# ScalarE takes over table copies and three normalisations, VectorE the expert add, and the block sums split six rows of nine

## The diff under test

ScalarE copies the table from PSUM, each copy one tile behind the turned tile's copy. For normalisations 1, 2 and 3 VectorE makes the reciprocal and a shift of minus mean times reciprocal (`ln_scale`), and ScalarE applies both with one activation per tile (`ln_apply` there); VectorE still applies normalisation 0. The expert rows are added to x on VectorE, not on GpSimd. The batch normalisation of x is spread between the folds. The router logits are products with the node tile as the stationary operand, 16 columns per tile, of which VectorE adds two groups of 8, in place of raw logits, a copy and a second product. `SPLIT` goes from 4 to 6. The diff leaves out the removed declarations of `raw` and two semaphores.

```diff
@@ -85,7 +85,7 @@
 NB = 5
 NH = 3
-SPLIT = 4
+SPLIT = 6
 FOLD = 5
 FOLDS = TILES // FOLD
@@ -199,7 +199,7 @@
         gidx = [sb(f"gidx{b}", [P, GROUP], I32) for b in range(2)]
         wrs = sb("wrs", [HALF, KD, 2 * EXPERTS], F32R)
-        add_halves = sb("add_halves", [2 * EXPERTS, EXPERTS])
+        shift = sb("shift", [P, TILES])
 
 
@@ -881,11 +879,6 @@
                       allow_small_or_imprecise_dtypes=True).then_inc(edge_set, 1)
 
-            for f in range(FOLDS):
-                fs = slice(f * FOLD, (f + 1) * FOLD)
-                pool.wait_ge(y_in[f], 2 * LANDED)
-                pool.tensor_tensor(x[:, fs, :], x[:, fs, :], yg[:, fs, :], ALU.add).then_inc(y_added, 1)
-
             pool.tensor_copy(one_row[:], ones[:]).then_inc(edge_w_ready, 1)
             pool.wait_ge(node_w_in, 16 * 5)
@@ -1233,40 +1226,24 @@
                     ins.then_inc(bn_turned, 1)
 
-            def raw_logits(s):
-
-                at, n = STEPS[s]
-                w = n * P + n * P % 2
-                lo = (at + n) * P - w
-                pe.wait_ge(x_low, at + n)
-                if s >= 1:
-                    pe.wait_ge(raw_copied, s)
-                for h, m in ((0, 2 * EXPERTS), (1, EXPERTS)):
-                    for k in range(KD):
-                        ins = pe.matmul(bank[4][0:m, 0:w], wrs[:, k, 0:m], xTs[h][:, k, lo:lo + w], start=h == 0 and k == 0, stop=h == 1 and k == KD - 1)
-                ins.then_inc(raw_mm, 1)
-
-            def mix_logits(s):
-
-                at, n = STEPS[s]
-                pe.wait_ge(raw_copied, s + 1)
-                for q in range(n):
-                    ins = pe.matmul(bank[3][0:P, (at + q) * EXPERTS:(at + q + 1) * EXPERTS], raw[s % 2][:, q * P:(q + 1) * P], add_halves[:], start=True, stop=True)
+            def logits(f):
+
+                pe.wait_ge(x_low, (f + 1) * FOLD)
+                for t in range(f * FOLD, (f + 1) * FOLD):
+                    at, ts = t * 2 * EXPERTS, slice(t * P, (t + 1) * P)
+                    for h, m in ((0, 2 * EXPERTS), (1, EXPERTS)):
+                        for k in range(KD):
+                            ins = pe.matmul(bank[3][0:P, at:at + m], xTs[h][:, k, ts], wrs[:, k, 0:m], start=h == 0 and k == 0, stop=h == 1 and k == KD - 1)
                 ins.then_inc(mix_mm, 1)
 
-            todo = list(range(NS))
             for f in range(FOLDS + 2):
                 if f < FOLDS:
                     turn_back(f)
                 if 1 <= f <= FOLDS:
                     for t in range((f - 1) * FOLD, f * FOLD):
                         turn(2, t, x_low, 0)
-                while todo and sum(STEPS[todo[0]]) <= (f - 1) * FOLD:
-                    s = todo.pop(0)
-                    raw_logits(s)
-                    if s >= 1:
-                        mix_logits(s - 1)
-            mix_logits(NS - 1)
+                if f >= 2:
+                    logits(f - 2)
 
             def dense_layer(e, b, s, layer):
@@ -1335,11 +1312,24 @@
                 act.activation(rstd[:, f * FOLD:(f + 1) * FOLD], mv[:, f * FOLD:(f + 1) * FOLD, 1], ACT.Sqrt, bias=eps1[0:P, 0:1]).then_inc(ln_std, 1)
 
+            def ln_apply(k, f):
+
+                act.wait_ge(ln_scaled, (k - 1) * FOLDS + f + 1)
+                for t in range(f * FOLD, (f + 1) * FOLD):
+                    act.activation(xn[:, t, 0:D], x[:, t, :], ACT.Identity, bias=shift[:, t:t + 1], scale=rstd[:, t:t + 1]).then_inc(ln_tile, 1)
+
+            def turn_copy(k, t):
+                act.wait_ge(turned, k * TILES + t + 1)
+                dst = xT if k < 2 else xTs[0]
+                act.activation(dst[:, :, t * P:(t + 1) * P], turn_bank(k, t)[:, 0:KD * P].rearrange("p (k e) -> p k e", k=KD), ACT.Copy).then_inc(turned_copied, 1)
+
             def turn_copies(k, f):
                 for t in range(f * FOLD, (f + 1) * FOLD):
-                    act.wait_ge(turned, k * TILES + t + 1)
-                    dst = xT if k < 2 else xTs[0]
-                    act.activation(dst[:, :, t * P:(t + 1) * P], turn_bank(k, t)[:, 0:KD * P].rearrange("p (k e) -> p k e", k=KD), ACT.Copy).then_inc(turned_copied, 1)
+                    turn_copy(k, t)
+
+            def table_copy(t):
+                act.wait_ge(tab_mm, t + 1)
+                act.activation(tab[:, t, :], bank[2 + t % 2][0:P, 0:TAB], ACT.Copy).then_inc(tab_copied, 1)
 
 
@@ -1347,7 +1337,11 @@
                     ln_sqrt(0, f)
                 if f >= 1:
-                    turn_copies(0, f - 1)
+                    for t in range((f - 1) * FOLD, f * FOLD):
+                        turn_copy(0, t)
+                        if t >= 1:
+                            table_copy(t - 1)
+            table_copy(TILES - 1)
 
             act.wait_ge(vec_in, 32)
@@ -1362,10 +1356,13 @@
                 act.wait_ge(att_shift, f + 1)
                 act.activation(sm8[:, 1, fs, 0:HEADS], sm8[:, 0, fs, 0:HEADS], ACT.Exp).then_inc(att_exp, 1)
+                if f == 1:
+                    act.wait_ge(rbf_stored, 2 * 16 * len(RBF_PIECES))
+                if f >= 1:
+                    turn_copies(1, f - 1)
                 ln_sqrt(1, f)
-                if f == 0:
-                    act.wait_ge(rbf_stored, 2 * 16 * len(RBF_PIECES))
-                turn_copies(1, f)
+                ln_apply(1, f)
+            turn_copies(1, FOLDS - 1)
             act.wait_ge(gate_shift, 1)
             act.activation(sm8[:, 2, :, :], sm8[:, 1, :, :], ACT.Exp).then_inc(gate_exp, 1)
@@ -1418,6 +1415,7 @@
             for f in range(FOLDS):
                 ln_sqrt(2, f)
+                ln_apply(2, f)
 
             def edge_silu(c, b):
@@ -1556,26 +1554,22 @@
             act.activation(csc[:, 0, :], cmv[:, :, 1], ACT.Sqrt, bias=eps1[:, 0:1]).then_inc(bn_std, 1)
             act.wait_ge(bn_scale, 1)
-            for f in range(FOLDS):
+
+            def bn_apply(f):
                 for k in range(KD):
                     act.activation(xT[:, k, f * FOLD * P:(f + 1) * FOLD * P], xT[:, k, f * FOLD * P:(f + 1) * FOLD * P], ACT.Identity,
                                    bias=csc[:, 2, k:k + 1], scale=csc[:, 1, k:k + 1]).then_inc(bn_applied, 1)
-            def raw_copies(s):
-                at, n = STEPS[s]
-                m = n * P
-                act.wait_ge(raw_mm, s + 1)
-                if s >= 2:
-                    act.wait_ge(mix_mm, s - 1)
-                act.activation(raw[s % 2][:, 0:m], bank[4][0:2 * EXPERTS, m % 2:m % 2 + m], ACT.Copy).then_inc(raw_copied, 1)
-
-            todo = list(range(NS))
-            for f in range(FOLDS + 2):
-                if f < FOLDS:
-                    ln_sqrt(3, f)
-                if 1 <= f <= FOLDS:
+
+            for f in range(2):
+                bn_apply(f)
+            for f in range(FOLDS):
+                ln_sqrt(3, f)
+                ln_apply(3, f)
+                if f + 2 < FOLDS:
+                    bn_apply(f + 2)
+                if f >= 1:
                     turn_copies(2, f - 1)
-                while todo and sum(STEPS[todo[0]]) <= (f - 1) * FOLD:
-                    raw_copies(todo.pop(0))
+            turn_copies(2, FOLDS - 1)
             act.wait_ge(mix_shift, 1)
             act.activation(sm8[:, 1, :, :], sm8[:, 0, :, :], ACT.Exp).then_inc(mix_exp, 1)
@@ -1626,6 +1620,12 @@
                     ins = dve.bn_aggr(mv[:, t, :], stats[:, t, :])
                 ins.then_inc(ln_var, 1)
+
+            def ln_scale(k, f):
+                fs = slice(f * FOLD, (f + 1) * FOLD)
+                dve.wait_ge(ln_std, k * FOLDS + f + 1)
+                step(dve.reciprocal(rstd[:, fs], rstd[:, fs]))
+                dve.scalar_tensor_tensor(shift[:, fs], mv[:, fs, 0], -1.0, rstd[:, fs], ALU.mult, ALU.mult).then_inc(ln_scaled, 1)
 
             def ln_apply(k, f):
@@ -1649,19 +1649,12 @@
             ins.then_inc(waug_ready, 1)
 
-            def table_copies(f):
-                for t in range(f * FOLD, (f + 1) * FOLD):
-                    dve.wait_ge(tab_mm, t + 1)
-                    dve.tensor_copy(tab[:, t, :], bank[2 + t % 2][0:P, 0:TAB]).then_inc(tab_copied, 1)
-
-            for f in range(FOLDS + 2):
+            for f in range(FOLDS + 1):
                 if f < FOLDS:
                     dve.wait_ge(x_in[f], LANDED)
                     ln_stats(0, f)
-                if 1 <= f <= FOLDS:
+                if f >= 1:
                     ln_apply(0, f - 1)
-                if f >= 2:
-                    table_copies(f - 2)
 
 
@@ -1686,8 +1679,7 @@
             dve.tensor_copy(wrs[:, :, 0:EXPERTS], wr[:]).then_inc(wr_halved, 1)
             dve.wait_ge(wr_halved, 1)
-            dve.tensor_tensor(wrs[:, :, EXPERTS:2 * EXPERTS], wr[:], wrs[:, :, 0:EXPERTS].bitcast(F32), ALU.subtract)
-            dve.tensor_tensor(add_halves[:], ident[0:2 * EXPERTS, 0:EXPERTS], ident[0:2 * EXPERTS, EXPERTS:2 * EXPERTS], ALU.add).then_inc(wr_halved, 1)
+            dve.tensor_tensor(wrs[:, :, EXPERTS:2 * EXPERTS], wr[:], wrs[:, :, 0:EXPERTS].bitcast(F32), ALU.subtract).then_inc(wr_halved, 1)
 
```

(30 more changed lines are left out.)

## What the kernel has to compute

```python
edge_index = jnp.stack([src, dst])
x = x + _L0_gnn_ref(_layernorm(x), edge_index, ...)    # attention: softmax over 4 heads, first 3125 edges
x = x + _L0_ffn_ref(_layernorm(x)[None], ...)[0]       # top-1 of 8 experts, capacity 489, FF 1024
x = x + _L1_gnn_ref(_layernorm(x), edge_attr, ...)     # see below
x = x + _L1_ffn_ref(_layernorm(x)[None], ...)[0]       # 8 dense experts mixed by a softmax

def _L1_gnn_ref(x, rbf, ..., ei):
    row, col = ei
    filt = silu(rbf @ Wf1 + bf1) @ Wf2 + bf2
    agg = segment_sum(x[col] * filt, row, num_segments=3125)
    h = silu(agg @ Wu1 + bu1) @ Wu2 + bu2
    return x + (gamma * (h - mean(h, 0)) * rsqrt(var(h, 0) + 1e-5) + beta)

def _L1_ffn_ref(x, Wr, br, ...):
    w = softmax(mean(x, axis=0) @ Wr + br)             # leading axis is 1, so one row of weights per node
    ...                                                # three layers of 256x256 for each expert
    return einsum('bfed,fe->bfd', y, w)
```

## Baseline

| what | value |
|---|---|
| time, median of 3 runs | 1763.14 us (1761.89 to 1764.01) |
| the profiled execution, its own time | 1762.54 us |
| its span in the trace | 1760.8 us |
| busy: PE, DVE, ACT, POOL | 1421.0, 1162.9, 992.2, 627.6 us |
| table stage: x starts to load, last table copy begins on VectorE | 0, 55.53 us |
| five VectorE normalising tiles (L1635), the next five table copies' mean | 1.70 us, 0.43 us each |
| expert rows: first GpSimd add begins, first store of normalised nodes on the chain | 430.65, 460.23 us |
| block sums: first and last on the chain (L1185, L1198) | 1039.14, 1236.81 us |
| batch normalisation begins (L1561), dense experts begin (L569) | 1250.40, 1312.56 us |
| DMA in the stretch 1052 to 1086 us | 99% busy, 378 GB/s |

### Its profile

The page is one execution under the profiler, slowest core; times in us unless marked ns, Lnnn a source line. Parts: engine busy times, 40 slices in busy tenths (PEclk is TensorE's granted clock), DMA queues, the critical chain, the costliest instruction groups (busy, mean ns, idle before and its releaser), DMA issues.

```text
span 1760.8 us, 34245 instructions
## 1 busy us (share of the span) xinstructions
PE 1421.0 (81%) x9211; PEld 1290.5 (73%) x9211; DVE 1162.9 (66%) x2506; ACT 992.2 (56%) x1866; POOL 627.6 (36%) x577
## 2 busy tenths in 40 slices
PE   5233079995388888888888859999589999999998
PEld 3233069994388888888888848888467799999998
DVE  5866977876776767767667766666555555555555
ACT  1323056673377777777777724444436566666665
POOL 0470812224377777777777730000200100111100
PEclk9655579997699999999999979999769999999999
DMA  7850284363466666666666669885100000000002
GB/s 224 304 177 0 64 302 159 123 213 100 150 201 198 201 189 199 203 187 200 199 193 200 194 246 341 298 299 199 56 0 1 19 1 19 19 18 18 1 0 73
DMA packets 115744, 254.64 MB, mean 145 GB/s; under 512 B 26655, under 2 KB 63132, under 8 KB 109262
## 3 DMA queue, kind: packets, MB, share of 16 engines
q1 hardware_dynamic: 88960, 189.72, 33.9%
q0 software_dynamic: 26704, 63.96, 10.0%
HBM read 157.08 MB, written 98.21 MB: 145 GB/s over the span
## 4 chain that ended last, share of the span: by engine, by line
PE 63%; DVE 19%; issue 7%; ACT 5%; DMA 3%; POOL 1%; DVEq 1%; SPq 0%; ACTq 0%; POOLq 0%
PE psum L569 42%; PE psum L1185 6%; DVE msgs L1999 6%; PE psum L1114 2%; DVE xws L1984 2%; ACT eh L1491 2%; DVE stats L1624 2%; DVE xn L1635 2%; PE psum L1169 1%; DVE runs L1760 1%; PE psum L1168 1%; PE psum L1189 1%; PE psum L1188 1%; PE psum L970 1%; PE psum L981 1%
## 5 line engine op out<-in xcount | busy, mean ns | idle before, releaser
L933 POOL DMA_INDIRECT msg_d<-msgs x416 | 424.4, 1020 | 159.3 <-DVE msgs L1999 94.0
L569 PE MATMUL psum<-wf2s,eh 128*128 128x256 f32 x2496 | 374.1, 286 | 82.8 <-DVE xws L1984 82.6
L569 PEld LDWEIGHTS psum<-wf2s,eh 128*128 128x128 f32 x2496 | 326.8, 191 | 104.0 <-DVE msgs L1999 95.0
L2130 DVE TENSOR_TENSOR h<-h_full,h 128x500 fp32r<-128x500 f32 (+1 forms) x224 | 152.6, 685 | 181.2 <-ACT h L1603 181.2
L1498 ACT ACTIVATE ends_x<-psum 128x256 f32<-128x256 f32 x416 | 161.8, 389 | 142.6 <-PE psum L1169 138.2
L1603 ACT ACTIVATE h_full<-psum,shf,scl 128x500 f32<-128x500 f32 (+1 forms) x224 | 163.0, 728 | 126.0 <-PE psum L569 124.6
L949 POOL CAST dw<-dw_full 128x1536 fp32r<-128x1536 f32 x8 | 13.0, 1629 | 591.8 <-PE psum L569 364.2
L1999 DVE TENSOR_TENSOR msgs<-psum,ends_x 128x256 f32<-128x256 f32 x416 | 174.3, 419 | 63.4 <-ACT ends_x L1498 62.8
L1989 DVE TENSOR_TENSOR eh<-eh_full,eh 128x512 fp32r<-128x512 f32 x208 | 144.1, 693 | 79.7 <-ACT eh L1491 75.0
L1603 ACT ACTIVATE h<-psum,shf,scl 128x500 fp32r<-128x500 f32 (+1 forms) x224 | 162.4, 725 | 0.0
L569 PEld LDWEIGHTS psum<-dw,h 128*125 128x125 f32 x1200 | 149.6, 186 | 12.7 <-DVE x_sb L2151 7.4
(11 more groups left out here) (249 smaller groups left out, 2546.6 us busy)
## 6 DMA issues: line engine op xcount, KB each, us to landing
half_in<-msg_d SPq DMA_DIRECT2D x50, 1161.0 KB
drow<-in_dst SPq DMA_DIRECT2D x104, 256.0 KB
w_full<-in_w SPq DMA_DIRECT2D x16, 1024.0 KB, 5.8
xw<-xn_d SPq DMA_DIRECT2D x208, 64.0 KB
msg_d<-zeros SPq DMA_DIRECT2D x25, 387.0 KB, 11.5
att3s<-att_high_d SPq DMA_DIRECT2D x208, 40.0 KB
msg_d<-msgs POOLq DMA_INDIRECT x416
rbf_full<-in_rbf_t SPq DMA_DIRECT2D x5, 832.0 KB, 13.2
```

The lines of the kernel that those rows point to most:

```text
L569: ins = pe.matmul(dst, l[i], r[j], start=first and at == 0, stop=last and at == n - 1)
L933: pool.indirect_dma_start(msg_d, bass.IndirectOffsetOnAxis(ap=msgs[b][:, t, D + 1:MSG_ROW].bitcast(I32), axis=0), msgs[b][:, t, :], None, ...
L2130: dve.tensor_tensor(dst[1][:, o, 0:m], h_full[layer][o][:, 0:m], dst[0][:, o, 0:m].bitcast(F32), ALU.subtract).then_inc(low, 1)
```

## Forecast, written ahead of the run

Five stages change, and VectorE was taken to bound three of them. Terms of 13, 8, 5, 13 and 3 us sum to 42 us less; 2 us allowed for clock losses leaves 40: 1723 us, range 1710 to 1742.

## On the chip

The edit saved 1.2% of the run time.

The changed kernel takes 1739.7 us (median of 4 runs, 1739.26 to 1745.69), against 1763.58 us before. The ratio is 0.9875, 95% interval 0.9856 to 0.9894: 22 us less, between 19 and 25 (the medians differ by 23.9 us). The profiled execution was the slowest of the four (1745.69 us, span 1743.9 us), so the traces show 16.9 us of the gain.

What follows compares the result with a forecast made beforehand.

Steps and rivals of the forecast that it cites:

- Attention stage: Attention folds: turned copies moved behind the exponential save 3.7 us for each of four folds; net 13 us less.
- Table stage: Table stage: VectorE loses 25 copies of 0.43 us, TensorE runs about 1.1 us a tile without gaps; 8 us less.
- Block sums: Block sums: six split rows save 0.40 us a half, mostly in the 36 halves interleaved with the layers; 13 us less.
- the first 14 halves: Block sums' first 14 halves: little gain, as VectorE would need about 3.1 us and transfers 3.1 us a half.
- Expert rows: Expert-row stage: a fold costs VectorE 4.4 us, last ScalarE tiles end near 455, not 460; 5 us less.
- Last stage: Last stage: waiting turned copies lengthen folds 1 and 2 by about 2 us, logits' tail shortens; net 3 us less.
- The strongest way to slower: Block sums: ScalarE copy and VectorE's 3.1 us not overlapping products, 4.0 us a half, 1768 us; chance of slower 0.03.

## Review

### Why the prediction was right in direction and near its upper end in size

The forecast was 1723 us with a range of 1710 to 1742; the kernel took 1739.7 us against 1763.58 us. The main causes of the measured 22 us are the two more split rows in the block sums (19 us less) and the shorter table and attention stages (19 us less together), of which ScalarE's order in the last stage gave back 14 us: with only the turned copies moved ahead of the normalising tiles the kernel took 1726.0 us. Of the five terms of the forecast two came out about as forecast, one was too small, and two failed, even in sign. That the time still fell inside the range is partly luck: the block sums gave 6 us more than their term, for a reason that the forecast had ruled out, and without these 6 us the time would be about 1746 us, outside the range.

- **Attention stage, forecast 13 us: right.** The claim was that the turned copies, paced by TensorE, held back the load of the exponential's table, and that a fold would shrink by 3.7 us. It shrank by 3.2 us, from 15.99 to 12.74, four times, and the stretch behind the last fold grew by 1.2 us. The size was a little off: from square root to exponential the forecast had 4.1 us, and it took 4.7 (99.46 to 104.14), of which five normalising tiles on ScalarE are 2.57. With this normalisation alone put back on VectorE, and the copies ahead of the load again, the kernel took 1753.6 us, and the load came 6.75 us behind the square root. The load takes 1.28 us; the Trainium skill, ScalarE: Activation LUTs, section What ACT_TABLE_LOAD costs, states about 1283 ns for it, and the trace agrees. Of the 1380 ns of drain that the same section adds for every switch this chain shows nothing: the load started 0.02 us behind the activation before it, and the exponential 0.01 us behind the load.
- **Table stage, forecast 8 us: right.** VectorE lost 25 copies of 0.43 us and TensorE's table products ran without gaps at 1.11 us a tile. The last table copy ended 6.5 us earlier (49.50, before 55.97), although the first load took 1.2 us longer in that trace, and the statistics of the first attention fold began 7.6 us earlier (84.45, before 92.02). What ends last ahead of them has changed too: before, VectorE waited 1.64 us for a gather there; now its own earlier work, shorter by the copies, runs up to that point. No run isolates this term; in the five variants with the same code up to there these statistics began at 82.0 to 83.6 us, 8.4 to 10.0 us earlier than before.
- **Block sums, forecast 13 us: right in mechanism, too small.** A split row costs TensorE 0.23 us and a float32 row 0.43 us, and of each half 0.38 us came back (3.10 to 2.72). The failed step is the claim that the first 14 halves would gain little, because VectorE (3.1 us) and the transfers (3.1 us at 378 GB/s) would hold them. They gave 5.1 us. The transfers ran at 422 GB/s, 2.8 us a half, so the earlier rate was demand and not a limit. VectorE's two instructions, 1.33 and 1.75 us, overlap in the trace and started a half every 2.91 us, not every 3.1. The other 36 halves gave 14.0 us where 13 was forecast. With four rows split again the kernel took 1759.0 us, so the split is worth 17 to 19 us.
- **Expert rows, forecast 5 us: failed.** Up to the last normalised tile it was right: 24.7 us from the landed rows instead of 29.1. But SyncE's program waits for the last add before it issues any of the ten stores. GpSimd's last add had ended 14.7 us ahead of the last tile (444.97 and 459.70), and the stores went out as the tiles came; VectorE's last add ends only 5.6 us ahead of it (431.62 and 437.22). So all ten issues (11.3 us) began at 432.5, the last transfer started 4.9 us behind the last tile, and the stage got 1.5 us longer. With the stores moved ahead of that wait the kernel took 1735.0 us, and the stage 33.5 us where it had 37.9 before any change: the 4.4 us came back. The step left out who else waits for the event whose producer moved.
- **Last stage, forecast 3 us less: failed, and the largest miss.** It grew by 14.3 us. The forecast said that ScalarE's turned copies would wait behind its own normalising and batch scaling, and put that at 2 us for each of two folds; to come out at 3 us less it needed some 7 us from a shorter tail of logits, for which it named no row. The second, third and fourth fold grew by 4.5, 7.1 and 3.5 us. The estimate followed ScalarE and VectorE but not the round trip: copy, subtraction, the PSUM bank it frees, TensorE's next turns, 4.0 us of logits in TensorE's order, and only then the next fold's turn back. In the trace before, the first two of these folds had VectorE's normalising on the chain at that point (1.87 and 1.71 us) and no logits; only the third had logits. The tail did not get shorter either: from the last statistics to the dense experts 22.3 us, before 20.7. Three runs place the cost. With the raw logits back and ScalarE's new order kept the kernel took 1744.6 us, no gain. With the normalisation back on VectorE and the old order it took 1729.0 us. With the turned copies moved ahead of the normalising tiles, and nothing else changed, it took 1726.0 us, and the stage 59.3 us. So it was the order, not the engine. Changing the logits alone brought nothing; with the copies first their 4.0 us still lie on the chain of two folds, and what the raw ones would take there was not run.
- **Not forecast: 2.8 us between the last layer and the batch scaling.** VectorE stood for 3.0 us and ScalarE for 2.2 us with nothing that the profile shows; before, VectorE waited 0.2 us there. The gap is in the trace of the changed kernel and of all six variants (VectorE 2.9 to 3.2 us), at the point where both engines leave a branch of the program:

```profile
1213.05 0.42 DVE L2028 BATCH_NORM_STATS2 cstat<-xT 128x6 f32<-128x250 f32 x1 [0.51 <-ACT xT L1460]
...
1215.22 1.28 ACT L1555 ACT_TABLE_LOAD   x1 [2.21 <-issue]
1216.50 0.71 DVE L2073 BATCH_NORM_AGGREGATE cmv<-cstat 128x2 f32<-128x60 f32 x2 [3.03 <-issue]
```

  The Trainium skill, Runtime: NRT & Kernel Launch, section Instruction fetch mechanics, states that a taken branch whose target lies outside the instruction window of two pages must fetch it first. That would fit, but the kernel before has the same branch and no such gap; no run here tests it, and the cause stays open.

The strongest way to slower that was named, ScalarE's copy and VectorE's subtraction not overlapping with the products, did not occur: TensorE was busy for 178.8 of 179.5 us of the block sums. Its price of 1768 us was also added up wrongly: it put 45 us on top of 1723 us, which still contains the 13 us less of the block sums; without them it would be 1781 us.

### What to carry to other kernels

When work moves to another engine, place it in that engine's order by what the rest of the loop waits for: the copy that frees a buffer for the next turn goes first, the tile that nobody needs yet goes after it. Moving two lines was worth 14 us here, as much as taking over a whole normalisation had brought in the attention stage. And look up every waiter of a semaphore whose producer moves, the store queue included: an event that used to come early can come last. A transfer rate read in a stage that another engine paces is a demand, not a limit, even where the busy share is 1.00; and the mean times of two instructions on one engine do not add up to its pace where their records overlap.

### What the runs showed of the hardware

- TensorE's logit products with 16 or 8 columns and a 125-column stationary tile came at 0.20 us each (20 in 4.00 us) at a granted clock of 0.50, the lower of the two levels (1.2 of 2.4 GHz), which the last stage had for most of its length (its mean is 0.54 in the changed kernel); in the block sums, where TensorE was busy without gaps, it was 1.00.
- ScalarE's normalising activation with a scale and a bias per row took 0.51 us a tile of 125x256 in a row of five (2.56 us), VectorE's subtract-and-multiply 0.34 us (1.70 us).
- In the first 14 halves the DMA moved 422 GB/s at a share of 1.01, so a half of 1161 KB (of 1024 bytes) needs 2.8 us; the kernel before moved 391 GB/s in that stretch at a share of 1.00.
- VectorE's instructions of 1.32 and 1.75 us, each following the other, started every 2.91 us as a pair, 0.16 us less than their sum.
- Stores cost SyncE 1.1 us an issue (ten in 11.26 us). All held back to one point, they put 4.9 us on the chain between the last tile (437.22) and the last transfer (442.12), where 0.4 us lay when they went out as the tiles came (433.33 to 433.71).
